# A polyphase up convolution: two of its four output blocks take their outer taps in one product, from a second, shifted copy of the image

## The chip, the cores and the metric

The kernel runs on one core of a Trainium2 chip, launched once. The metric is the device time of a launch in microseconds, the median of three runs. A core has TensorE (PE, with its weight loads shown apart as PEld), VectorE (DVE), ScalarE (ACT), GpSimd (POOL) and SyncE (SP, which here only issues DMA transfers). Each works through its own instructions in order and waits on semaphores for the others.

## The reference, cut to what matters

```
x = x + conv_block(group_norm(x))          # up-convolve, leaky relu, down-convolve
t = tokens(x)
t = t + causal_attention(layer_norm(t))
t = t + expert_choice_ffn(layer_norm(t))

def conv_block(x):                         # x is (16, 32, 32, 32), read as B, C, H, W
    x = (x + bias).reshape(B * C, 1, H, W) # every channel apart, one filter for all
    x = repeat(repeat(x, 2, axis=2), 2, axis=3)
    x = conv_same(x, up_filter)            # 12 x 12 taps
    x = leaky_relu(x, 0.2) * sqrt(2)
    x = conv_same(x, dn_filter)            # 12 x 12 taps
    return x[:, :, ::2, ::2]
```

The change touches the up convolution alone. Doubling an image and filtering it with twelve taps comes to seven taps on the image itself (three on either side) for each of the two output rows that an image row gives.

## The kernel before, in words

There are 16 images in four groups of four. An image lies on 128 partitions and 256 columns: partition 32r + c holds positions w = 4j + r of the first convolved axis (r is 0 to 3, j is 0 to 7) and position c of the second, and column 8h + j holds channel h. `x_all` holds a group of four images side by side in fp32; ACT's "image" makes the fp16 high part of it in `xin` and DVE's "image_low" the fp16 low part (L559, L713). Both work on a group in two pieces, `PIECES`: image 0, then images 1 to 3. `xin` has room for two groups.

The second axis is filtered by matrices built at the start: `UU` holds, for every partition and both fp16 parts, ten blocks of 128 filter columns. Partition block r has the seven taps in blocks 3 - r to 9 - r and noughts elsewhere (`filter_place`; two of the four are placed by SP's DMAs, one by ACT, one by DVE). Taken at block 4k - t + 6, all 128 partitions together give output position 4j + t from the input positions 4(j + k) + r. So an output block t needs k = 0, where all four partition blocks have taps, and neighbours k = -1 or 1 where some have: for t = 0 it is -1 (three of the four), for t = 1 it is -1 (r = 2 and 3) and 1 (r = 0), for t = 2 it is -1 (r = 3) and 1 (r = 0 and 1), for t = 3 it is 1 (three). That is ten filter matrices an image. Each is three matmuls (high x high, high x low, low x high), so an image takes 30. For k = 0 a matmul reads 256 columns in a row; for a neighbour it reads, in each of the 32 rows of eight, the seven columns that have one, and writes the other seven (`within`). The four output blocks t stand side by side in two banks of `psB`. ACT reads them from there through the leaky relu into `y`, POOL makes the low part, and the down convolution works in the same way with `DD`, also 30 matmuls, into `psA`.

The order of the work is one hand-made list, `EVENTS`: nine events ahead (`FIRST`), steps t from -9 on in which each entry of `STEP` takes its image or group, and a tail (`LAST`). Every engine goes through this list and does its own part of each event. An image's up product comes in the step 5 ahead of its softmax; "image_low" of groups 1, 2 and 3 comes in steps -1, 3 and 6, and the first up product of these groups in steps -1, 3 and 7. PE waits for `xin_ready` at the first two images of a group (L969). SP's own part is small: loads, two filter copies into `UU` (L435), the `yQ` copies of the softmax shift (two in every step, L443), the expert weights, the output.

## Time and profile before

| | |
|---|---|
| median of 3 runs | 402.37 us (402.27 to 402.54) |
| the profiled execution, first to last instruction | 400.3 us |
| PE busy, instructions | 348.1 us, 3046 matmuls |
| DVE, ACT, POOL busy | 306.9, 258.9, 239.5 us |
| matmuls of the up convolution | 480 |
| up product of image 4, 8, 12 starts at | 59.17, 125.71, 205.62 us |

The profiled execution is one run; its span leaves out what lies before the first and after the last instruction, and the difference to the median is 2.1 us. A PE interval of matmuls is the time from the start of one to that of the next; each lasts longer than that (273 ns), since they overlap. A step in the middle of the program lasts 17 to 24 us.

### The profile page before, as it was taken

What the parts mean: (1) busy time and instruction counts of PE and PEld (TensorE: products, weight loads), DVE (VectorE), ACT (ScalarE), POOL (GpSimd) and SP (SyncE); (2) the same over time, 40 slices, a digit from 0 to 9 for tenths busy, and PEclk for the clock granted to TensorE, in tenths of its full rate; (3) what the DMA queues carried; (4) which work ended last, traced back from release to release, by engine and by line L of the source; (5) the groups of instructions that cost most, each with busy time, mean ns of one, the idle gap of its engine ahead of it and who ended that gap; (6) DMA issues with size and microseconds to landing.
All of it is one profiled execution on the core that took longest, in us unless ns stands there. A gap on an engine that the chain in (4) does not pass through costs nothing.

```text
span 400.3 us, 7849 instructions
## 1 busy us (share of the span) xinstructions
PE 348.1 (87%) x3046; PEld 260.0 (65%) x3046; DVE 306.9 (77%) x558; ACT 258.9 (65%) x347; POOL 239.5 (60%) x141
## 2 busy tenths in 40 slices
PE   1299999999899999999599999999986887979775
PEld 1188867667687676757477677686764545646675
DVE  3777879777969878699769786986998995766621
ACT  1132453897987959698476788898696887832500
POOL 5234454386678798787635989756497975153000
PEclk9999999999999999999799999999998997998755
DMA  4810000000000000000000000000020000000311
GB/s 142 169 25 1 2 2 0 3 2 0 3 2 2 2 0 3 2 1 2 0 2 2 2 2 2 2 2 2 0 55 1 3 0 25 19 0 2 106 53 52
DMA packets 16193, 6.93 MB, mean 17 GB/s; under 512 B 6767, under 2 KB 16029, under 8 KB 16157
## 3 DMA queue, kind: packets, MB, share of 16 engines
q1 hardware_dynamic: 13440, 5.78, 5.5%
q10 hardware_dynamic: 2717, 0.66, 1.1%
q8 instruction: 24, 0.39, 0.4%
q14 instruction: 12, 0.10, 0.1%
HBM read 3.63 MB, written 2.11 MB: 14 GB/s over the span
## 4 chain that ended last, share of the span: by engine, by line
PE 57%; DVE 15%; ACT 10%; issue 9%; DMA 4%; POOL 3%; ACTq 1%; SPq 0%; DVEq 0%; POOLq 0%
PE psB L912 13%; PE psA L912 11%; PE psB L1028 5%; ACT Pp L602 5%; PE psA L1013 4%; PE psB L1049 4%; PE psA L1095 3%; DVE negmax L770 3%; PE psA L902 3%; PE psA L1057 3%; PE psA L1073 2%; DVE Pp L395 2%; DMA x_all<-in_x_dram 1%; POOL Pp L395 1%; DVE xin L713 1%
## 5 line engine op out<-in xcount | busy, mean ns | idle before, releaser
L395 POOL TENSOR_TENSOR Pp<-e,Pp 128x1024 f16<-128x1024 f32 x45 | 107.4, 2393 | 11.7 <-ACT Pp L602 11.5
L770 DVE TENSOR_REDUCE negmax<-psA 128x1 f32<-128x512 f32 (+7 forms) x128 | 90.7, 750 | 18.3 <-PE psA L1016 17.6
L601 ACT ACTIVATE e<-psB 128x1024 f32<-128x1024 f32 (+1 forms) x80 | 76.6, 957 | 9.9 <-PE psB L1031 4.6
L602 ACT ACTIVATE Pp<-psB 128x1024 f16<-128x1024 f32 (+1 forms) x80 | 76.8, 960 | 0.0
L912 PE MATMUL psB<-xin,UU 128*128 128x224 f16 (+1 forms) x480 | 56.3, 276 | 1.1 <-ACT Pp L602 0.6
L1013 PE MATMUL psA<-zK,yQ 128*128 128x512 f16 (+1 forms) x192 | 49.1, 339 | 9.1 <-DVE uT L790 4.9
L912 PE MATMUL psA<-y,DD 128*128 128x224 f16 (+1 forms) x480 | 55.1, 273 | 0.0
L1028 PE MATMUL psB<-yQ,zK 128*128 128x512 f16 (+1 forms) x192 | 49.1, 335 | 6.9 <-ACT Pp L602 3.5
L912 PEld LDWEIGHTS psB<-xin,UU 128*128 128x128 f16 x480 | 46.7, 99 | 9.8 <-ACT oT L606 1.5
L912 PEld LDWEIGHTS psA<-y,DD 128*128 128x128 f16 x480 | 46.8, 98 | 5.5
L481 POOL TENSOR_TENSOR zrstd<-zrstd,power 128x8 f32<-128x8 f32 x16 | 26.3, 1643 | 29.9 <-DVE zrstd L750 29.6
L503 POOL TENSOR_TENSOR y<-y 128x1024 f16<-128x1024 f32 x16 | 36.6, 2290 | 9.7 <-ACT y L566 9.7
L395 DVE TENSOR_TENSOR Pp<-e,Pp 128x1024 f16<-128x1024 f32 (+1 forms) x35 | 40.0, 1148 | 1.3 <-ACT Pp L602 1.3
L563 ACT ACTIVATE y<-psB 128x1024 f16<-128x1024 f32 x16 | 16.4, 1024 | 35.6 <-PE psB L912 35.6
L1049 PE MATMUL psB<-Pp,zV 128*64 128x128 f16 (+7 forms) x512 | 36.3, 293 | 1.4 <-DVE Pp L395 1.2
L1049 PEld LDWEIGHTS psB<-Pp,zV 128*64 128x64 f16 x512 | 24.7, 111 | 18.0 <-issue 5.4
L481 POOL TENSOR_TENSOR urstd<-urstd,power 128x16 f32<-128x16 f32 (+1 forms) x9 | 26.2, 2915 | 8.0 <-DVE urstd L816 7.7
L1028 PEld LDWEIGHTS psB<-yQ,zK 128*128 128x128 f16 x192 | 17.2, 100 | 20.9 <-ACT zV L583 5.5
L1031 PE MATMUL psB<-ident_b,mask_b 128*128 128x128 bf16 x128 | 28.3, 221 | 0.0
L511 POOL COPY z<-z 128x512 f16<-128x512 f16 x16 | 9.8, 610 | 29.9 <-DVE z L761 29.9
L1013 PEld LDWEIGHTS psA<-zK,yQ 128*128 128x128 f16 x192 | 17.2, 103 | 15.5 <-DVE uT L790 5.8
L1016 PE MATMUL psA<-mask_b,ident_b 128*128 128x128 bf16 x128 | 26.3, 225 | 0.0
(164 smaller groups left out, 602.6 us busy)
## 6 DMA issues: line engine op xcount, KB each, us to landing
x_all<-in_x_dram SPq DMA_DIRECT2D x4, 512.0 KB, 4.1
out_dram<-x_all SPq DMA_DIRECT2D x8, 256.0 KB, 2.3
yQ<-rows SPq DMA_DIRECT2D x32, 2.0 KB
Pp<-filter_tables ACTq DMA_DIRECT2D x4, 121.9 KB, 4.2
w_halves<-y SPq DMA_DIRECT2D x12, 32.0 KB, 1.8
cst<-shape_constants SPq DMA_DIRECT2D x1, 326.5 KB, 4.2
y<-in_L_ffn_weight_dram SPq DMA_DIRECT2D x4, 64.0 KB, 2.1
xin<-in_L_ffn_weight_dram SPq DMA_DIRECT2D x1, 256.0 KB, 3.5
```

Source lines behind the costliest of these rows:

```text
L395: return engine.tensor_tensor(Pp[:, n % 2, 1, o:o + N], e32[:, (NU * n + i) % 3, 0:N], Pp[:, n % 2, 0, o:o + N], ALU.subtract)
L481: return nc.gpsimd.tensor_tensor(v, v, power[:, 0:1].broadcast_to([P, n]), ALU.pow)
L503: nc.gpsimd.tensor_tensor(low, y32[:, :], high, ALU.subtract).then_inc(y_ready, 1)
L601: nc.scalar.activation(e32[:, m % 3, 0:N], slot(e)[:, 0:N], ACT.Exp)
L602: nc.scalar.activation(Pp[:, n % 2, 0, UOFF[e[2]]:UOFF[e[2]] + N], slot(e)[:, 0:N], ACT.Exp).then_inc(b_drained, 1)
L770: ins = nc.vector.tensor_reduce(negmax[:, n % 2, m - 1:m], s[:, at:at + P * m], X, ALU.max, negate=True)
L912: ins = nc.tensor.matmul(within(out_cols, -shift), m, within(v, shift), start=i == 0, stop=i == len(matrices) - 1)
L1013: ins = nc.tensor.matmul(s[:, lo:hi], yQ[:, n % 3, P * (m - 1):P * m], zK[:, n % 3, lo - at:hi - at], start=True, stop=not diagonal)
L1016: ins = nc.tensor.matmul(s[:, hi - P:hi], ident_b[:, :], mask_b[:, :], start=False, stop=True)
L1028: ins = nc.tensor.matmul(s[:, lo:hi], zK[:, n % 3, P * j:P * j + P], yQ[:, n % 3, P * j + lo - at:P * j + hi - at], start=True, stop=not d ...
L1031: ins = nc.tensor.matmul(s[:, lo:lo + P], mask_b[:, :], ident_b[:, :], start=False, stop=True)
L1049: ins = nc.tensor.matmul(rows, zV[:, n % 3, j, :], probs_j[:, :, :, C * odd:C * odd + C], start=j == 0 and part == 0, stop=j == KT - 1 and ...
```

## The change

The image parts no longer lie in rows of eight columns but in rows of nine (`ROW`), the first of which is zero: `img_all` takes the place of `xin`, and ACT's and DVE's writes and PE's reads of it go by rows of eight at a pitch of nine. POOL clears the zero columns once, at the start.

A second tensor `mixed`, with room for one group, holds the same image shifted by one column: partitions 0 to 63 (r = 0 and 1) have the column after, partitions 64 to 127 (r = 2 and 3) the column before; at a row's end they meet a zero column. SP fills it by DMA, SBUF to SBUF, in the event "image_low": for each of the two pieces, after DVE's part of it, two copies of 64 partitions. From the second group on SP first waits until the last up product of the group before is done.

With `mixed`, output blocks t = 1 and t = 2 take both their neighbours in one filter matrix of full width. The filter blocks for it are 9 and 8 of `UU`: r = 0 and 1 have their taps there already, r = 2 and 3 get theirs by two further small copies of SP at the start (`filter_wrap`), for which PE and ACT wait with the other two. So there are eight filter matrices an image, 24 matmuls. Their order is t = 0, 1, 3, 2, and at the first two images of a group PE waits for `mixed_ready` ahead of t = 1. The weights of the experts, which lay in `xin` and `w1_halves`, now lie in `img_all` and `mixed`. The pieces of the diff below are, in this order, of the tensors, of SP, of POOL, of DVE (ACT's write of the high part goes by the same rows) and of PE.

```diff
+ROW = JW + 1
+WIDE = GB * H * ROW + ROW + 1
-        xin = sb("xin", [P, 2, SLOT])
+        img_all = sb("img_all", [P, 2, 2, WIDE], F16)
+        mixed = sb("mixed", [P, 2, WIDE], F16)
...
+        def padded(v):
+            return v[:, 0:GB * H * ROW].rearrange("p (h j) -> p h j", j=ROW)[:, :, 1:ROW]
+        img = [[padded(img_all[:, i, j, :]) for j in range(2)] for i in range(2)]
+        img_mixed = [padded(mixed[:, j, :]) for j in range(2)]
...
+        def filter_wrap(r):
+            q, n = slice(C * r, C * r + C), r - 1
+            return (UU[q, :, SPAN - n:SPAN, :, :].rearrange("p i m q t -> p i (m q t)"),
+                    U_parts[q, :, 0:n, :, :].rearrange("p i m q t -> p i (m q t)"))
...
+            for r in (R - 2, R - 1):
+                place_to, place_from = filter_wrap(r)
+                sp.dma_start(place_to, place_from).then_inc(UU_ready, 16)
...
+                elif name == "image_low":
+                    if g == 0:
+                        sp.wait_ge(edges_zero, 1)
+                    else:
+                        sp.wait_ge(b_filled, BU["up", GB * g - 1] + 1)
+                    for i, piece in enumerate(PIECES):
+                        sp.wait_ge(xin_ready, 2 * g + 1 + i)
+                        lo, hi = ROW * image_rows(piece).start, ROW * image_rows(piece).stop
+                        for half, shift in ((slice(0, 2 * C), 1), (slice(2 * C, P), -1)):
+                            sp.dma_start(mixed[half, :, lo + 1:hi], img_all[half, g % 2, :, lo + 1 + shift:hi + shift]).then_inc(mixed_ready[i], 16)
...
+            nc.gpsimd.memset(img_edges, 0.0).then_inc(edges_zero, 1)
...
-                        nc.vector.tensor_tensor(img[n % 2][1][:, lo:hi], x_all[:, n, lo:hi], img[n % 2][0][:, lo:hi],
+                        of = image_rows((lo, hi))
+                        nc.vector.tensor_tensor(img[n % 2][1][:, of], x_all[:, n, lo:hi].rearrange("p (h j) -> p h j", j=JW), img[n % 2][0][:, of],
                                                 ALU.subtract).then_inc(xin_ready, 1)
...
                     if n == 0:
-                        pe.wait_ge(UU_ready, 16 * 2)
+                        pe.wait_ge(UU_ready, 16 * 4)
                         pe.wait_ge(UU_copied, 2)
-                    parts = [v[:, BC * (n % GB):BC * (n % GB) + BC] for v in img[n // GB % 2]]
-                    for t in range(R):
+                    of = slice(H * (n % GB), H * (n % GB) + H)
+                    parts = [v[:, of] for v in img[n // GB % 2]]
+                    both = [v[:, of] for v in img_mixed]
+                    for t, k in ((0, -1), (1, None), (3, 1), (2, None)):
+                        if n % GB <= 1 and t == 1:
+                            pe.wait_ge(mixed_ready[n % GB], 32 * (n // GB + 1))
                         ins = convolve(s[:, BC * t:BC * t + BC],
-                                       [(UU[:, i, R * k - t + NS - 1, :, :], parts[j], k) for k in (-1, 0, 1) if 0 <= R * k - t + NS - 1 < SPAN
+                                       [(UU[:, i, NS - 1 - t, :, :], parts[j], 0) for i, j in ((0, 0), (0, 1), (1, 0))] +
+                                       [(UU[:, i, R - t + NS - 1, :, :], both[j], 0) if k is None else (UU[:, i, R * k - t + NS - 1, :, :], parts[j], k)
                                         for i, j in ((0, 0), (0, 1), (1, 0))])
```

On PE the up product of image 0 stands so in the program before (output and operands, the columns that a matmul writes, how many alike, and what the first waits for):

```order
L912 MATMUL psB<-xin,UU 128x256 [waits UU_copied,UU_ready,xin_ready]
L912 MATMUL psB<-xin,UU 128x256 x2
L912 MATMUL psB<-xin,UU 128x32x7 x3
L912 MATMUL psB<-xin,UU 128x256 x3
L912 MATMUL psB<-xin,UU 128x32x7 x6
L912 MATMUL psB<-xin,UU 128x256 x3
L912 MATMUL psB<-xin,UU 128x32x7 x6
L912 MATMUL psB<-xin,UU 128x256 x3
L912 MATMUL psB<-xin,UU 128x32x7 x3
```

And so now:

```order
L952 MATMUL psB<-img_all,UU 128x256 [waits UU_copied,UU_ready,xin_ready]
L952 MATMUL psB<-img_all,UU 128x256 x2
L952 MATMUL psB<-img_all,UU 128x32x7 x3
L952 MATMUL psB<-img_all,UU 128x256 [waits mixed_ready0]
L952 MATMUL psB<-img_all,UU 128x256 x2
L952 MATMUL psB<-mixed,UU 128x256 x3
L952 MATMUL psB<-img_all,UU 128x256 x3
L952 MATMUL psB<-img_all,UU 128x32x7 x3
L952 MATMUL psB<-img_all,UU 128x256 x3
L952 MATMUL psB<-mixed,UU 128x256 x3
```

Twelve narrow matmuls have gone and six full ones on `mixed` have come, and a wait stands behind the first six.

On SP, before, from the filter copies on (the `yQ` copies are those of the softmax shift of images 0 and 1):

```order
L435 DMA UU<-Pp 32x2x896 [waits U_split,fills_ready]
L435 DMA UU<-Pp 32x2x896
L443 DMA yQ<-rows 1x8x128 [waits a_drained]
L443 DMA yQ<-rows 1x8x128
L443 DMA yQ<-rows 1x8x128 [waits a_drained]
```

And now, as far as the second group's first copies:

```order
L455 DMA UU<-Pp 32x2x896 [waits U_split,fills_ready]
L455 DMA UU<-Pp 32x2x896
L458 DMA UU<-Pp 32x2x128
L458 DMA UU<-Pp 32x2x256
L476 DMA mixed<-img_all 64x2x287 [waits xin_ready,edges_zero]
L476 DMA mixed<-img_all 64x2x287
L476 DMA mixed<-img_all 64x2x863 [waits xin_ready]
L476 DMA mixed<-img_all 64x2x863
L476 DMA mixed<-img_all 64x2x287 [waits xin_ready,b_filled]
L476 DMA mixed<-img_all 64x2x287
```

Two filter copies and eight copies into `mixed` have come ahead of the first `yQ` copy; groups 2 and 3 have four each further on.

## Rows read from the trace of the kernel before

**Rows 1.** The page: busy time and share by engine; the chain's costliest lines.

```profile
PE 348.1 (87%) x3046; PEld 260.0 (65%) x3046; DVE 306.9 (77%) x558; ACT 258.9 (65%) x347; POOL 239.5 (60%) x141
...
PE psB L912 13%; PE psA L912 11%; PE psB L1028 5%; ACT Pp L602 5%; PE psA L1013 4%; PE psB L1049 4%; PE psA L1095 3%; DVE negmax L770 3%; PE psA L902 3%; PE psA L1057 3%; PE psA L1073 2%; DVE Pp L395 2%; DMA x_all<-in_x_dram 1%; POOL Pp L395 1%; DVE xin L713 1%
```

**Rows 2.** Stretches: length, then busy us (instructions) of PE, PEld, DVE, ACT, POOL, clock, DMA.

```profile
26.45:59.17 32.72, 31.58 (x281) 26.91 (x282) 26.82 (x75) 15.36 (x23) 15.98 (x11) 1.00 0.00 1
59.17:125.71 66.54, 63.20 (x608) 47.76 (x607) 54.76 (x91) 51.55 (x71) 43.16 (x26) 1.00 0.01 2
125.71:205.63 79.92, 73.95 (x675) 54.42 (x674) 67.94 (x105) 62.05 (x85) 61.16 (x34) 0.96 0.01 2
205.63:266.82 61.19, 60.01 (x556) 44.62 (x555) 50.40 (x85) 47.41 (x65) 48.09 (x26) 1.00 0.01 2
```

**Rows 3.** Waits of PE from 26.45 to 266.8: us, times, longest.

```profile
PE psA L1013 <- DVE uT L790: 4.1, 1, 4.1
```

**Rows 4.** The chain that ended last, 14 to 80: start, us, what.

```profile
29.15 3.28 PE psB L912 x30
...
36.81 0.46 PE psB L990 x4
...
38.69 1.66 POOL zrstd L481
...
69.17 1.75 DMA yQ<-rows
```

**Rows 5.** Groups by shape, PE, whole run: count, busy us, mean ns, idle before.

```profile
L912 PE MATMUL psA<-y,DD 128*128 128x224 f16 x288 | 34.2, 273 | 0.0
...
L912 PE MATMUL psA<-y,DD 128*128 128x256 f16 x192 | 23.6, 273 | 0.0
```

**Rows 6.** DVE busy in one stretch: length, busy us (instructions), clock, DMA.

```profile
172.10:195.90 23.80, 23.46 (x32) 0.98 0.00 1
```

**Rows 7.** Longest waits of ACT, whole run.

```profile
ACT y L563 <- PE psB L912: 35.6, 16, 4.1
```

**Rows 8.** Instructions in order of time on SP: start, us, what.

```profile
18.74 1.40 SPq L435 DMA_DIRECT2D UU<-Pp  x2
...
68.35 1.49 SPq L443 DMA_DIRECT2D yQ<-rows  x2
...
132.71 1.31 SPq L443 DMA_DIRECT2D yQ<-rows  x2
```

**Rows 9.** DMA issues: count, KB each, median us from issue to landing.

```profile
UU<-Pp SPq DMA_DIRECT2D x2, 112.0 KB, 2.3
```

**Rows 10.** Instructions in order of time on PE and DVE, alike ones merged.

```profile
21.90 4.55 PE L912 MATMUL psB<-xin,UU 128*128 128x256 f16 x30
...
58.53 1.28 DVE L713 TENSOR_TENSOR xin<-x_all,xin 128x256 f16<-128x256 f32 x2
...
59.17 3.45 PE L912 MATMUL psB<-xin,UU 128*128 128x256 f16 x30
...
124.52 1.29 DVE L713 TENSOR_TENSOR xin<-x_all,xin 128x256 f16<-128x256 f32 x2
...
125.71 3.44 PE L912 MATMUL psB<-xin,UU 128*128 128x256 f16 x30
...
190.20 4.81 DVE L713 TENSOR_TENSOR xin<-x_all,xin 128x256 f16<-128x256 f32 x2
...
195.96 0.93 PE L1013 MATMUL psA<-zK,yQ 128*128 128x512 f16 x2 [4.08 <-DVE uT L790]
...
205.62 3.44 PE L912 MATMUL psB<-xin,UU 128*128 128x256 f16 x30
```

**Rows 11.** Line L713 alone: shortest, median, longest ns, first and last start.

```profile
L713 DVE TENSOR_TENSOR xin<-x_all,xin x8: 411/952/2871, 20.9 to 192.1; 128x256 f16<-128x256 f32 x4, 128x768 f16<-128x768 f32 x4
```

**Rows 12.** Stretches, PE alone: length, busy us (instructions), granted clock, DMA.

```profile
100.70:101.95 1.25, 0.00 (x1) 1.00 0.02 7
...
195.96:201.47 5.51, 5.51 (x30) 0.50 0.00 0
```

More of the change, by code:

```diff
@@ L310, in hybrid_kernel, with image_rows @@
         U_parts = early[:, 4096:4096 + NS * P].bitcast(F16).rearrange("p (i m q t) -> p i m q t", i=2, m=NS, q=2)
-        img = [[xin[:, i, :].bitcast(F16)[:, SLOT * j:SLOT * j + SLOT] for j in range(2)] for i in range(2)]
+        def padded(v):
+            return v[:, 0:GB * H * ROW].rearrange("p (h j) -> p h j", j=ROW)[:, :, 1:ROW]
+        img = [[padded(img_all[:, i, j, :]) for j in range(2)] for i in range(2)]
+        img_mixed = [padded(mixed[:, j, :]) for j in range(2)]
+        img_edges = img_all[:, :, :, 0:WIDE - 1].rearrange("p i j (h c) -> p (i j) h c", c=ROW)[:, :, :, 0]
+        def image_rows(piece):
+            lo, hi = piece
+            return slice(lo // JW, hi // JW)
         y_parts = [[y[:, i, :].bitcast(F16)[:, SLOT * j:SLOT * j + SLOT] for j in range(2)] for i in range(2)]
@@ L355, in hybrid_kernel @@
         xin_sum, xin_high, xin_ready = sem("xin_sum"), sem("xin_high"), sem("xin_ready")
+        edges_zero, mixed_ready = sem("edges_zero"), [sem(f"mixed_ready{i}") for i in range(2)]
         y_ready = sem("y_ready")
@@ L558, in _ @@
                         act.wait_ge(xin_sum, 2 * n + 1 + i)
[L559 removed]
+                        nc.scalar.activation(img[n % 2][0][:, image_rows((lo, hi))], x_all[:, n, lo:hi].rearrange("p (h j) -> p h j", j=JW),
+                                             ACT.Copy).then_inc(xin_high, 1)
                 if name == "up":
@@ L594, in _ @@
                     if n == 0:
-                        act.wait_ge(UU_ready, 16 * 2)
+                        act.wait_ge(UU_ready, 16 * 4)
                         act.wait_ge(UU_copied, 2)
@@ L905, in within, with by_row @@
             def within(v, shift):
-                return v.rearrange("p (h j) -> p h j", j=JW)[:, :, max(0, shift):JW + min(0, shift)]
+                return v[:, :, max(0, shift):JW + min(0, shift)]
+            def by_row(v):
+                return v.rearrange("p (h j) -> p h j", j=JW)
             def convolve(out_cols, matrices):
-                for i, (m, v, shift) in enumerate(sorted(matrices, key=lambda a: a[2] != 0)):
-                    ins = nc.tensor.matmul(within(out_cols, -shift), m, within(v, shift), start=i == 0, stop=i == len(matrices) - 1)
+                for i, (m, v, shift) in enumerate(matrices):
+                    ins = nc.tensor.matmul(within(by_row(out_cols), -shift), m, within(v, shift), start=i == 0, stop=i == len(matrices) - 1)
                 return ins
```

8 lines of the change are left out of this document (3 added, 5 removed).

## The prediction

> **What bounds the kernel now.** First the page, for shares: TensorE (PE) is busy 87% of a span of 400.3 us and carries 57% of the chain that ended last, and the line of the two convolutions, L912, is its largest entry, 13% of it for the up products (psB) and 11% for the down products (psA) [rows 1]. A mean share hides stages, so next the busy times by stretch: from the end of image 0's up product (26.45) to the end of image 15's (266.8) PE is idle in only 11.6 of 240 us [rows 2], and the waits of that stretch show one large gap, 4.1 us for DVE's `uT` [rows 3]. So PE is the bound where up products stand, and PE time taken from there should mostly come off the end. After 266.8 no up product runs; a gain or a loss made before is just carried along.
>
> **What an up matmul costs.** In the chain an up product takes 3.28 us for 30 matmuls, 109 ns each [rows 4]. Does the narrow shape (224 columns, 32 rows of seven) cost less than the full one (256)? Each of the 16 down products has both, and a group's busy time ends with about 0.16 us of overlap (273 ns less 109). Full: (23.6 - 16 x 0.27) / 176 = 110 ns. Narrow: (34.2 - 16 x 0.27) / 272 = 110 ns [rows 5]. A row of seven costs as much as one of eight, though half of the narrow matmuls start their rows one fp16 element off. So a matmul is worth 109 ns in either shape.
>
> **What is removed.** Per image, 30 up matmuls become 24, so 6 x 0.109 = 0.655 us of PE, 10.5 us over 16 images. Twelve of the 18 narrow ones go, six full ones come (the mixed ones), and all moving operands are now read from rows of eight at a pitch of nine. No row of before shows such a read. Nearest is the row of seven at a pitch of eight, at an element offset or none, at no extra cost per row beyond its eight slots: I take 109 ns. Below that is excluded: 256 contiguous columns take 109. Above, the bound is one line per element slot: one more slot per row is 109 / 8 = 13.6 ns a matmul (122.6), three more 150, and twice the time 218.
>
> How much of 0.655 reaches the end? The chain leaves two up products out. Around image 2's it goes from PE's products at 36.81 over POOL at 38.69 [rows 4]; that product's saving I put at nothing. Before the 4.1 us gap DVE is busy for 23.46 of 23.80 us, through image 11's up product and up to its `uT` [rows 6], so PE would only arrive earlier at that gap; nothing either. Images 0, 4 and 8 are counted below. For the other eleven I take 0.9, since PE is nearly full and the engine that follows, ACT's `y`, waits for the product every time (35.6 us, 16 times) [rows 7]: 11 x 0.655 x 0.9 = **-6.5 us**. Bounds: 0.6 of it (-4.3) and all of it with images 2 and 11 (-8.5).
>
> **What is added: a wait for a copy.** For each group of four images DVE's `image_low` releases SP, SP issues two copies for the first image and two for the other three, and PE now waits for them before its second output block (t = 1), that is, after six matmuls. Queued behind it on PE are the 18 other up matmuls and then the scores and the down product; ACT's `y` waits for them. What a copy takes: an issue holds SP 0.70 us (1.40 for two), a 112 KB one lands 2.3 us after its issue began, a small one of `yQ` 1.75 [rows 4, 8, 9]. The first copies hold 64 x 2 x 287 x 2 bytes = 73 KB: I take 2.0 us, and 1.75 to 2.3 as bounds.
> - Group 1: the first piece of `image_low` is done at 58.53 + 0.41 = 58.94 (0.41 is the shortest of its eight, [rows 11]) and image 4's product starts at 59.17 [rows 10], at its wait by 59.83. The second copy is issued at 59.64 and lands at 61.65. PE stalls 1.8 us, less 0.655 saved: **+1.15** (0.9 to 1.45).
> - Group 2: done at 124.52 + 0.41 = 124.93, product at 125.71 [rows 10], at its wait by 126.37; the second copy is issued at 125.63 and lands at 127.65. Stall 1.25, net **+0.6** (0.35 to 0.9).
> - Group 3: done at 190.20 + 4.81 = 195.0, product at 205.62 [rows 10]: the copy is hidden by 10 us. The copies for images 1, 5, 9 and 13 are issued next and have a whole image's step to land in.
> - Group 0: SP issues two more filter copies after those at 18.74 to 20.14 [rows 8], the last at 20.85; small ones, so landing at 22.6 to 23.2, and image 0's product starts at 22.8 and not 21.90. The mixed copies are issued at 21.5 and 22.2 and land at 24.2. That product took 4.55 us where later ones take 3.45 [rows 10], so its first ten or so matmuls ran at about half rate: six of them take 1.3 us, to 24.1, hence no stall to speak of. The other 18 take 2.0 to 3.8, ending at 26.2 to 28.3 where it was 26.45: **+0.6** (-0.25 to +1.85). PE is nearly full behind it [rows 2], so it is carried.
>
> On SP nothing is late: behind the copies stand the `yQ` copies, which start at 68.35 after group 1's and at 132.71 after group 2's [rows 8], some 5 us after the last issue there. The image operations of ACT, POOL's extra fill and DVE's two keep their counts; with rows at a pitch of nine DVE's first piece could at worst double, +0.4 at images 4 and 8 each. POOL's fill comes at the start, where POOL goes on to wait for image 0's statistics.
>
> **Sum.** -6.5 + 1.15 + 0.6 + 0.6 = -4.15 us against the profiled span of 400.3. What lies around the span, 2.1 us to the median of 402.37, does not change: **398.2 us**. Its own range: all gains and least stalls, -8.5 + 1.0 = 394.9; least gains and greatest stalls, -4.3 + 4.2 + 0.8 = 403.1.
>
> **Rivals.**
> 1. *Padded rows are read slower* (could end on the slow side). Place: 18 of 24 matmuls of every image. At nine slots a row the saving is 0.655 - 18 x 0.0136 = 0.41 us an image: 11 x 0.41 x 0.9 = -4.1, stalls 2.35 + 3 x 0.245 = 3.1, so 401.4. With g the extra ns a matmul, the sum -6.5 + 0.18 g + 2.35 + 0.054 g is nought at g = 18: from about 127 ns a matmul on, the change loses. At 11 slots (150 ns) it is +5.4, 407.8; at twice the time 13 x 1.31 + 8.2 = +25, 427. For it: rows of seven are charged eight slots, so reads or writes are counted in lumps. Against it: an odd start costs a row of seven nothing [rows 5].
>  The Trainium skill has a rule that bears on this: "SBUF — State Buffer", section "Door 1: The DMA port swizzle", says that SBUF is read in lines of 16 bytes, that repeated hits in a line run at full rate and that each crossing to a new line pays. Rows of eight at 18 bytes straddle two lines in 28 of 32 cases. If the line is kept from row to row, 36 lines stand against 32, at seven hits or more each, and it would stay at 398.2; if each row fetches its own, 60 lines, close to the doubled case. No row here shows which.
> 2. *The stalls cost the clock.* After the 4.1 us gap PE's granted clock was 0.50 for 5.5 us (1.2 GHz), half of which, 2.7 us, is lost; after a 1.25 us gap it stayed 1.00 [rows 12]. If stalls of 1.8 and 1.25 us act like the long one, +5.4: 403.6. The short gap speaks against it.
> 3. *PE is not what limits.* If DVE, POOL and the chains between them take up all but 0.4 of the gain, -2.9 + 2.35: 401.8. PE's few idle us speak against it.
>
> **How the numbers follow.** Forecast 0.60; rival 1 at nine slots 0.13, dearer 0.12; rival 2 0.10; rival 3 0.05. The range 394.8 to 404.5 holds the forecast's own, the mild case of rival 1 and rivals 2 and 3, and leaves out the dear rows. About 0.2% is what a measurement can tell. Faster by more: most of the forecast, half of rival 1's mild case, little of the rest, 0.67. Within: 0.12. Slower: 0.21.
>
> **What would show it.** Right: an up product of 24 matmuls in some 2.62 us where no copy is awaited; images 4 and 8 with a break of 1 to 2 us after six matmuls, ended by the DMA of `mixed`; image 12 with none; steps some 0.6 us shorter. Wrong: matmuls on `img_all` or `mixed` further apart than 115 ns; a granted clock below 1.00 behind the breaks; PE gaps that grow by what the products lost.

## The result: slower, by one part in a hundred

The changed kernel takes 406.47 us (406.22 to 406.52, four runs), the kernel before on the same chip 402.32 (401.72 to 402.54): ratio 1.0097, 95% interval 1.0063 to 1.0131. Forecast were 398.2, so the sign was wrong and the time lies outside the range. In the experiments below runs of one kernel can spread by 10 us and more, the longer ones at a lower mean granted clock, and the ratios rest on the runs within 1.5% of the fastest of the same kernel.

First the page and the waits of PE between images 0 and 15, which answer to [rows 1] and [rows 3]:

```profile
PE 345.0 (85%) x2950; PEld 251.5 (62%) x2950; DVE 310.6 (77%) x558; ACT 258.9 (64%) x347; POOL 241.6 (60%) x142
...
PE psA L952 10%; PE psB L952 9%; PE psB L1073 5%; ACT Pp L637 5%; PE psA L1058 4%; PE psB L1094 4%; PE psA L1102 3%; PE psA L1140 3%; DVE negmax L806 3%; PE psA L1118 2%; PE psA L938 2%; DVE Pp L409 2%; DMA mixed<-img_all 2%; DVE img_all L749 1%; ACT e L636 1%
```

```profile
PE psA L1058 <- DVE uT L826: 4.2, 1, 4.2
PE psB L952 <- DMA mixed<-img_all: 3.9, 3, 1.9
```

PE's busy time fell by 3 us only, though 96 matmuls of 109 ns (10.5 us) went. The up products' share of the chain fell from 13% to 9%, and the copies stand there with 2%. The three waits for them are those of images 0, 4 and 8 (0.28, 1.88 and 1.75 us); the prediction had the last two and no stall to speak of at image 0. Image 4 in order of time on PE (start, us, what; in brackets the idle time before and what ended it), and the clock behind it and behind image 8's wait (stretch, its length, PE busy with instructions, granted clock, DMA), which answer to [rows 10] and [rows 12]:

```profile
62.44 0.87 PE L952 MATMUL psB<-img_all,UU 128*128 128x256 f16 x6
65.19 0.54 PE L952 MATMUL psB<-img_all,UU 128*128 128x256 f16 x3 [1.88 <-DMA mixed<-img_all]
65.57 0.53 PE L952 MATMUL psB<-mixed,UU 128*128 128x256 f16 x3
65.94 1.87 PE L952 MATMUL psB<-img_all,UU 128*128 128x256 f16 x9
```

```profile
65.19:68.30 3.11, 3.11 (x19) 0.67 0.49 124
68.30:70.00 1.70, 1.70 (x11) 0.59 0.00 0
...
133.20:135.60 2.40, 2.39 (x19) 1.00 0.59 156
```

After six matmuls PE stands still for 1.88 us; the first six behind the break are still quick, and from 66.26 to 69.68 the granted clock is at 0.50 (1.2 GHz), so that matmuls and scores there take twice their time. Image 8's wait is this row, and behind it the clock stays at 1.00:

```profile
133.21 0.54 PE L952 MATMUL psB<-img_all,UU 128*128 128x256 f16 x3 [1.75 <-DMA mixed<-img_all]
```

An up product without a wait, image 7's:

```profile
113.30 1.24 PE L952 MATMUL psB<-img_all,UU 128*128 128x256 f16 x9
...
114.37 0.53 PE L952 MATMUL psB<-mixed,UU 128*128 128x256 f16 x3
114.74 1.23 PE L952 MATMUL psB<-img_all,UU 128*128 128x256 f16 x9
...
115.80 0.53 PE L952 MATMUL psB<-mixed,UU 128*128 128x256 f16 x3
```

Three full matmuls from 114.37 to 114.74 are 123 ns each. The first nine (six full ones, three narrow) take 1.07 us. Over the whole trace a full matmul is 122 ns from its start to the next one's, a narrow one 111; in the kernel before both are 109. The whole product lasts 3.04 us where it was 3.45 [rows 10]: 0.41 saved and not 0.655.

And a place that the prediction had passed over, the start: first DVE in the kernel before, then DVE and POOL in the changed one.

```profile
5.63 0.34 DVE L654 COPY pads<-dnrow 32x12 f32<-32x12 f32 x1 [5.63 <-DMA dnrow<-in_L_conv_dn_filter_dram]
```

```profile
5.62 2.67 DVE L689 COPY pads<-dnrow 32x12 f32<-32x12 f32 x1 [5.62 <-DMA dnrow<-in_L_conv_dn_filter_dram]
5.71 2.65 DVE L691 CAST ident_b<-cst 128x128 bf16<-128x128 f32 x1
```

```profile
5.90 2.36 POOL L511 MEMSET img_all<- 128x516 f16 x1
```

Two small operations of DVE, 0.34 and 0.32 us in the kernel before, run until POOL's new fill of the zero columns ends at 8.26. DVE's first sum of the filter chain starts at 16.04 where it was 13.97, and SP's first filter copy into `UU` at 20.81 where it was 18.74, both 2.07 us later. Image 0's product starts 2.93 us later, at 24.83: PE now waits for the wrapped filter rows too, which landed at 24.74.

How far the changed kernel is behind the one before, in us, at the start and the end of up products: image 0's end +3.36, image 4's start +3.28, image 5's start +6.12, image 8's start +4.88, image 8's end +6.40, image 12's end +4.66, image 15's end +3.44, the end of the span +4.41.

### The profile page after: what moved, and what is told of

It is laid out like the page before. It is cut to its first block, busy times and chain, and to the rows that moved or that the text cites. A ratio compares the mean times of both kernels' runs of the same rounds, so it can differ in the third digit from the quotient of the medians.

```text
span 404.7 us, 7680 instructions
## 1 busy us (share of the span) xinstructions
PE 345.0 (85%) x2950; PEld 251.5 (62%) x2950; DVE 310.6 (77%) x558; ACT 258.9 (64%) x347; POOL 241.6 (60%) x142
## 4 chain that ended last, share of the span: by engine, by line
PE 51%; DVE 20%; ACT 10%; issue 10%; DMA 5%; POOL 2%; SPq 1%; ACTq 1%; DVEq 0%; POOLq 0%
PE psA L952 10%; PE psB L952 9%; PE psB L1073 5%; ACT Pp L637 5%; PE psA L1058 4%; PE psB L1094 4%; PE psA L1102 3%; PE psA L1140 3%; DVE negmax L806 3%; PE psA L1118 2%; PE psA L938 2%; DVE Pp L409 2%; DMA mixed<-img_all 2%; DVE img_all L749 1%; ACT e L636 1%
## 5 line engine op out<-in xcount | busy, mean ns | idle before, releaser
L952 PE MATMUL psB<-img_all,UU 128*128 128x256 f16 (+1 forms) x288 | 41.9, 291 | 6.1 <-DMA mixed<-img_all 3.9
L537 POOL TENSOR_TENSOR y<-y 128x1024 f16<-128x1024 f32 x16 | 36.6, 2286 | 10.5 <-ACT y L601 10.5
L952 PEld LDWEIGHTS psB<-img_all,UU 128*128 128x128 f16 x288 | 27.9, 100 | 16.0 <-DMA mixed<-img_all 5.0
## 6 DMA issues: line engine op xcount, KB each, us to landing
mixed<-img_all SPq DMA_DIRECT2D x8, 215.8 KB, 3.3
mixed<-img_all SPq DMA_DIRECT2D x8, 71.8 KB, 2.2
```

The costliest lines, as they stand in the source:

```text
L537: nc.gpsimd.tensor_tensor(low, y32[:, :], high, ALU.subtract).then_inc(y_ready, 1)
L952: ins = nc.tensor.matmul(within(by_row(out_cols), -shift), m, within(v, shift), start=i == 0, stop=i == len(matrices) - 1)
```

## Experiments

Two things had to be told apart: what the added work costs where it stands (the fill, the padded rows, the copies), and whether PE time taken away arrives at the end at all. Each time below is the median of the runs, with the lowest and highest. Beside it stands the end of image 15's up product ("up 15") in the profiled run, since the change does nothing behind it; a profiled run is one run, and not always a middle one. In the kernel before up 15 ends at 266.8, in the changed one 270.2.

### The fill

The changed kernel with POOL's fill behind DVE's first casts (e1), and the kernel before with such a fill alone (e12):

```diff
+            pool.wait_ge(masks_ready, 3)
             nc.gpsimd.memset(img_edges, 0.0).then_inc(edges_zero, 1)
```

```diff
             nc.gpsimd.memset(pooled[:, :, :], 1.0).then_inc(fills_ready, 1)
+            nc.gpsimd.memset(xin[:, :, :].rearrange("p i n -> p (i n)").bitcast(F16).rearrange("p (n c) -> p n c", c=8)[:, :, 0], 0.0)
```

> The changed kernel with one edit: POOL's fill of the zero columns waits until DVE has made its first three casts. Theory (the fill, 2.36 us on POOL at 5.90, holds up DVE's 0.34 us copy of the reversed filter, which takes 2.67 us, and with it the whole filter chain): DVE's copy is back at 0.34 us, the first filter sum starts near 13.97 and not 16.04, and the kernel takes 406.5 - 2.1 = 404.4 us. Rival (the filter DMAs only happened to land late in that run): the copy and the sum stay where they are or move at random, 406.5 us.

> The kernel before with one strided fill more at the place where the changed kernel has it, 512 elements a partition in steps of 16 bytes, and nothing else. Theory (the fill holds up VectorE's copies that run beside it): the copy of the reversed row and the first cast take 2 us or more in place of 0.3 and less, up 0 starts 2 us later, 404.3. Rival (it was the four transfers, or the order of the start): 402.3.

Measured: e1 404.46 us (404.4 foreseen; 402.09 to 412.84, ten runs), ratio to the kernel before 1.0033 (1.0006 to 1.006); up 15 ends at 268.0. DVE at the start in e1, then DVE in e12:

```profile
5.50 0.48 DVE L690 COPY pads<-dnrow 32x12 f32<-32x12 f32 x1 [5.50 <-DMA dnrow<-in_L_conv_dn_filter_dram]
5.58 0.47 DVE L692 CAST ident_b<-cst 128x128 bf16<-128x128 f32 x1
```

```profile
5.35 2.93 DVE L655 COPY pads<-dnrow 32x12 f32<-32x12 f32 x1 [5.35 <-DMA dnrow<-in_L_conv_dn_filter_dram]
5.43 2.92 DVE L657 CAST ident_b<-cst 128x128 bf16<-128x128 f32 x1
```

The fill takes 2.37 us in e1 too, but nothing waits for it. In e12 nothing is new but the fill, and image 0's product starts 2.0 us later and ends 2.8 later (one run, 409.92, with the clock at half for longer behind up 15, so its time says little). The 2 us are the fill's. The Trainium skill, "SBUF — State Buffer", section "SBUF: two separate sides", says that a DVE operation in a mode that takes two ports and a GpSimd operation share a pair of ports as an exclusive lock, and that whichever starts first holds off the other for its whole instruction. These rows agree in that 0.34 us becomes 2.67, until the fill ends; in which mode DVE's copy runs, no row shows.

### The rows

The kernel before with padded rows alone, all 30 matmuls kept, written and read as in the changed kernel, with no copy and no fill (e2), and e1 with a pitch of ten, data from the third column on (e3):

```diff
-        xin = sb("xin", [P, 2, SLOT])
+        img_all = sb("img_all", [P, 2, 2, WIDE], F16)
```

```diff
-ROW = JW + 1
-WIDE = GB * H * ROW + ROW + 1
+ROW = 10
+LEAD = 2
+WIDE = GB * H * ROW + ROW + 2
...
-            return v[:, 0:GB * H * ROW].rearrange("p (h j) -> p h j", j=ROW)[:, :, 1:ROW]
+            return v[:, 0:GB * H * ROW].rearrange("p (h j) -> p h j", j=ROW)[:, :, LEAD:LEAD + JW]
```

> The kernel before with one edit: the image parts lie in rows at a pitch of nine; 30 matmuls an image, no copy, no wait, no fill. Theory (a row of eight at a pitch of nine is charged one slot more): the 12 full matmuls of an image stand 122.5 ns apart, the 18 narrow ones 109 as before; 12 x 13.5 = 0.16 us an image, 2.6 us in all, nearly all of it on the path: 404.7 us. Rival (only the mixed tensor or its DMA slows the reads): all at 109 ns, 402.3 us.

> As e1, with rows at a pitch of ten and the eight columns starting at an even one, so every row starts on four bytes. One look at the interval of full matmuls tells three readings of the 122.5 ns at a pitch of nine apart. Words of four bytes (half of the rows of nine begin on an odd element and touch five words): back to 109 ns, 24 matmuls in 2.62 us and about 404.4 - 3.9 = 400.5 us. A fixed slot for each row that does not join the next: 122.5 ns, 404.4 us. Everything between the first and the last column is read, gaps too: 320 slots, 136 ns, 408.3 us.

Measured: e2 410.56 us (406.28 to 414.69, four runs), ratio 1.0143 (1.0012 to 1.0274); up 15 ends at 270.8, and behind it PE is at half clock for longer than before, so the time is above the 404.7 foreseen. e3 404.87 (one run); up 15 ends at 267.1. The same up product, image 7's, in e2 and then in e3:

```profile
109.46 3.64 PE L929 MATMUL psB<-img_all,UU 128*128 128x256 f16 x30
```

```profile
109.70 1.15 PE L954 MATMUL psB<-img_all,UU 128*128 128x256 f16 x9
...
110.68 0.49 PE L954 MATMUL psB<-mixed,UU 128*128 128x256 f16 x3
111.01 1.15 PE L954 MATMUL psB<-img_all,UU 128*128 128x256 f16 x9
...
111.99 0.49 PE L954 MATMUL psB<-mixed,UU 128*128 128x256 f16 x3
```

In e2 the product is 0.19 us longer than before, in 16 images 3.1 us of the 4.0 that up 15 is late; full matmuls are 122 ns apart, narrow ones 111. In e3 all are 109 ns apart (0.33 us for three of `mixed`). So no fixed charge for a row shows, and a read of rows with gaps costs nothing by itself. What fits both is a count of 4-byte words. At a pitch of nine every other row of eight begins on an odd fp16 element and touches five words in place of four, 144 for 128 in a matmul, and 109 x 144 / 128 = 122.6. A row of seven touches four either way. At a pitch of ten all rows begin on an even element. The 16-byte lines of the Trainium skill ("SBUF — State Buffer", section "Door 1: The DMA port swizzle") do not: rows of 16 bytes at a pitch of 20 cross from line to line in 24 of 32 cases, at 18 in 28, and at 20 no charge is seen.

But e3's time is that of the fixed slot, a reading that the 109 ns rule out. Part of the gain went at image 8: its wait became 2.10 us, and now the clock fell behind it.

```profile
129.66:133.41 3.75, 3.75 (x19) 0.56 0.45 110
```

### The waits for the copies

Three ways around them: the copies made by DVE itself into rows of eight (e5; `mixed` at a pitch of eight, POOL clears it, filter wraps by DVE, blocks in the order 0, 3, 1, 2), the blocks at a pitch of ten in that order (e9), the image operations moved half a step forward (e10).

```diff
+                        for half in (slice(0, 2 * C), slice(2 * C, P)):
+                            copy_to, copy_from = shifted_copy(n % 2, half, slice(lo // JW, hi // JW))
+                            ins = nc.vector.tensor_copy(copy_to, copy_from)
```

```diff
-                    for t, k in ((0, -1), (1, None), (3, 1), (2, None)):
+                    for t, k in ((0, -1), (3, 1), (1, None), (2, None)):
```

```diff
-STEP = [batch(1, "score", 2), once(-1, "image_low", 1), batch(3, "z_rstd"), once(3, "image_low", 2),
+STEP = [batch(1, "score", 2), batch(3, "z_rstd"),
...
-        group(6, "logit_exp"), batch(5, "up"), once(13, "w1", 0), group(7, "wT"), batch(0, "prob", 2),
-        once(2, "image", 2), once(6, "image", 3), once(1, "gn_var", 2), group(3, "mean", 0), once(18, "mean", 3, 1),
+        group(6, "logit_exp"), batch(5, "up"), once(-2, "image", 1), once(13, "w1", 0), group(7, "wT"), batch(0, "prob", 2),
+        once(2, "image_low", 2), once(6, "image", 3), once(1, "gn_var", 2), group(3, "mean", 0), once(18, "mean", 3, 1),
...
-        batch(4, "down"), batch(1, "zV"), once(-2, "image", 1), batch(0, "low", 2), once(-3, "small", 2),
+        batch(4, "down"), batch(1, "zV"), once(-2, "image_low", 1), once(1, "image", 2), batch(0, "low", 2), once(-3, "small", 2),
```

> The same 24 matmuls, with the three suspected costs taken out: the image parts and the shifted copy lie in dense rows of eight; DVE makes the shifted copy itself right after its low part (two copies of 64 partitions for each piece; its zero columns are filled once, after DVE's first casts); DVE also makes the two small filter copies; the output blocks are taken in the order 0, 3, 1, 2. Theory (the saving of 0.655 us an image is real and was eaten by padded rows, waits for the DMA and POOL's fill): all up matmuls 109 ns apart, 2.62 us a product, no break at images 4 and 8; images 1 to 3 carry nothing, twelve others do: 402.3 - 7.9 = 394.4 us. Rival (PE does not limit, DVE does, and gets some 1 to 2 us more in each group): 402 us or more.

> The kernel at a pitch of ten with the blocks taken in the order 0, 3, 1, 2, so that twelve matmuls in place of six stand ahead of the wait for the copy. Theory (a break costs its own length and, where it lets the clock fall, about 1.5 us more): the breaks of 1.9 to 2.1 us at images 4 and 8 become 1.3 to 1.5, image 0's goes: 0.65 us less three times where the clock falls all the same: 402.9; where it no longer falls, 401.4. Rival (the copy lands later by as much, because what it waits for follows PE): no change, 404.9.

> The kernel at a pitch of ten with the image parts of groups 1 and 2 made about half a step earlier (their entries moved in the table of steps: image 1 behind the up product of its step, image_low 1 where image 1 stood; image 2 and image_low 2 moved forward in the same way), so that the copies are issued before the up products of images 4 and 8 begin. Theory (late copies make the breaks): images 4 and 8 start as before and take 2.8 us without a break; image 0's wait of 0.8 us stays: 402.3 + 0.8 - 5.8 - 1.3 = 396.0, up to 1 us more for what ACT and DVE now do earlier. Rival (the steps moved forward delay the attention of the step they moved into by as much, 2 x 2 us): 400 or more.

Measured: e5 416.07 us (415.04 to 416.6), ratio 1.0355 (1.0305 to 1.0406), up 15 at 271.3. e9 404.51 (402.29 to 405.91, ten runs), ratio 1.0018 (0.997 to 1.0065), up 15 at 264.5. e10 411.1 (408.6 to 412.2, four runs), ratio 1.0168 (1.0045 to 1.029), up 15 at 267.6.

In e5 the products take 2.79 us with no break, and PE waits for DVE instead. DVE's copies, and PE's wait for `uT`:

```profile
126.39 0.65 DVE L742 COPY mixed<-xin 64x448 f16<-64x448 f16 x2
...
196.25 4.18 DVE L742 COPY mixed<-xin 64x448 f16<-64x448 f16 x2
```

```profile
203.80 0.93 PE L1047 MATMUL psA<-zK,yQ 128*128 128x512 f16 x2 [8.14 <-DVE uT L819]
```

Two copies of 448 columns take 0.65 us, and 4.18 where POOL is at work beside them. In a stretch that DVE fills [rows 6] the 4.1 us gap became 8.1. The rival held, DVE has no room there. That is not all of e5's loss: at up 15 it is 4.5 us behind, and 9.2 more are lost behind it, with PE at half clock for 34.1 us (table below).

In e9 twelve matmuls stand ahead of the wait. At image 8:

```profile
126.36 1.48 PE L954 MATMUL psB<-img_all,UU 128*128 128x256 f16 x12
129.28 0.50 PE L954 MATMUL psB<-img_all,UU 128*128 128x256 f16 x3 [1.44 <-DMA mixed<-img_all]
```

1.44 us for 2.10, shorter by six matmuls, and the clock behind it is 1.00 where e3 had 0.56. Up 15 ends 2.6 us earlier than in e3; the copies did not move along with PE. The median of the ten runs, 404.51, is the rival's time all the same; the profiled run is the shortest of them.

In e10 the products of images 4 and 8 have no break. But ACT's and DVE's operations now stand ahead of the attention's in their queues, and PE waits there:

```profile
60.57 0.52 PE L1060 MATMUL psA<-zK,yQ 128*128 128x512 f16 x2 [2.52 <-DVE negmax L808]
```

Image 4's product starts 4.7 us later than before, where e3's started 1.4 later; a wait of 2.94 us for ACT at 107.3 does it again. The wait was exchanged for another, as the rival had it. At up 15 this leaves e10 0.9 us behind; as in e5, 9.2 us more are lost behind it.

### The waits undone

Images 0, 4 and 8 keep their 30 matmuls on the image, so that nothing waits for a first copy, and image 0 no longer for the wrapped filter rows; POOL's fill comes late as in e1; at a pitch of ten (e7) and of nine (e8), and with image 12 as well (e13, pitch of nine). Blocks 8 and 9 of `UU`, which now hold wrapped rows, are read over 64 partitions there.

```diff
+                    if n % GB == 0 and n < B - GB:
+                        for t in range(R):
+                            outer = [(UU[0:2 * C if R * k - t + NS - 1 >= SPAN - 2 else P, i, R * k - t + NS - 1, :, :],
+                                      parts[j][0:2 * C if R * k - t + NS - 1 >= SPAN - 2 else P], k)
+                                     for k in (-1, 1) if 0 <= R * k - t + NS - 1 < SPAN for i, j in ((0, 0), (0, 1), (1, 0))]
```

> The kernel of the late fill at a pitch of ten, but images 0, 4 and 8 take their 30 matmuls on the images themselves as before (the two outer blocks that hold a wrapped half are read over their first 64 partitions), so that up 0, 4 and 8 wait for no copy and up 0 for no wrapped filter rows; copies of first pieces are left out for groups 0 to 2. Theory (the added time is what the copies' breaks cost, with the clock that falls behind them): no break at images 4 and 8, 109 ns a matmul, and the three stretches carry what they carried in the run at a pitch of ten without its breaks: up 5 to 8 0.61 us an image, up 9 to 12 0.43, up 12 to 15 0.66, in sum -5.8 us against before: 396.5, with 1.7 more or less for how long the clock stands at half in the last 70 us. Rival (PE does not set the end any more, so matmuls taken away come back as waits elsewhere): 400 or more.

> The same with a pitch of nine. Theory (rows of eight at a pitch of nine cost nine slots, 122.5 ns): 13 images save 0.41 us in place of 0.65, three pay 0.19, and what is carried is 4.2 - 0.5 = 3.7 us: 398.6. Rival (the pitch does not matter once the breaks are gone): the same time as at ten.

> The kernel that keeps the 30 matmuls for images 0, 4 and 8, at a pitch of nine, with image 12 treated in the same way, so that no first piece is copied at all: 12 images at 24 matmuls, 4 at 30. Theory: 0.6 us of TensorE's time more than with image 12 changed, and two transfers fewer beside the break of 4.1 us at 192: 399.0 to 399.7 where the clock behind up 15 is that of the kernel before. Rival (what is left of the lead goes where the clock is granted): 402 or more.

Measured: e7 405.24 us (403.27 to 406.28, ten runs), ratio 1.007 (1.0043 to 1.0098), up 15 at 261.7. e8 403.34 (399.06 to 411.57, ten runs), ratio 0.9953 (0.989 to 1.0015), up 15 at 263.8. e13 403.31 (402.59 to 408.91, twelve runs), ratio 1.0032 (1.0002 to 1.0062), up 15 at 265.2.

At up 15 the theory holds: e7 is 5.1 us ahead of before (5.8 foreseen), e8 3.0 (3.7). At the end e7's profiled run, the longest of its ten, is 4.2 us behind; e8's, one of its two shortest, arrives 3.0 us ahead (3.7 foreseen), but its other runs take up to 411.57. e13 is 1.6 us ahead at up 15, and its time is the rival's. No term of the prediction can lose e7's 9 us where the two programs have the same instructions. So the gain alone was measured, the kernel before with six matmuls of each up product left out:

```diff
-                                       [(UU[:, i, R * k - t + NS - 1, :, :], parts[j], k) for k in (-1, 0, 1) if 0 <= R * k - t + NS - 1 < SPAN
+                                       [(UU[:, i, R * k - t + NS - 1, :, :], parts[j], k) for k in (-1, 0, 1) if 0 <= R * k - t + NS - 1 < SPAN and not (t in (1, 2) and k == -1)
```

> The kernel before with six of the 30 matmuls of each up product left out (the products of the row ahead in blocks 1 and 2), and nothing else: part of the result is missing. It is the change's gain without any of its costs. Theory (the matmuls taken away are time only as far as TensorE's clock stays where it was; with fewer of them the clock is granted at half for longer, as in the run that kept images 0, 4 and 8 at a pitch of ten: up product 15 ended 5.3 us earlier than before, and the end came 4.2 us later): up product 15 ends 5 to 8 us earlier, the time is 398 to 405, and the time from there to the end is longer than the 133.5 us of before. Rival (that run lost its lead to something of the padding, the copies or the queues): 394 to 397, with 133 to 135 us from the end of up 15 to the end.

Measured: ten runs, 403.37 us (394.53 to 404.52). The ratio, 0.9896 (0.9853 to 0.9939), rests on the four shortest, 394.53 to 400.09; the other six take 402.98 to 404.52, which is no gain. The profiled run is one of the six (404.35). In it up 15 ends at 259.9, 6.9 us earlier, and the rest takes 142.7 us in place of 133.5. Its second stretch behind up 15, from 18.5 us on (length, PE busy with instructions, granted clock, DMA):

```profile
278.38:289.88 11.50, 11.28 (x81) 0.70 0.09 23
```

So the bare gain is there at up 15, and the theory held: it is lost behind it in most runs, without any padding, copy or queue that is new, and kept in some.

### The clock behind up 15

The stretches behind up 15 in the kernel before, and then in e7 (from up 15's end: 18.5 us, 11.5, 25 and 51; length, PE busy with instructions, granted clock, DMA):

```profile
266.77:285.27 18.50, 16.70 (x162) 1.00 0.01 1
285.27:296.77 11.50, 11.21 (x106) 1.00 0.19 41
296.77:321.77 25.00, 18.62 (x174) 0.93 0.03 5
321.77:372.77 51.00, 43.36 (x328) 0.90 0.06 17
```

```profile
261.67:280.17 18.50, 16.71 (x162) 1.00 0.00 1
280.17:291.67 11.50, 11.28 (x81) 0.70 0.09 25
291.67:316.67 25.00, 20.20 (x170) 0.86 0.07 12
316.67:367.67 51.00, 42.52 (x322) 0.81 0.04 9
```

In the first 18.5 us both do the same work at full clock. In the next 11.5 before does 106 matmuls, e7 81: from 280.43 to 287.26 its clock is at half, and from there on more often than before. Ahead of it stand two breaks of PE, 0.81 us at 268.9 and 0.98 us at 276.9, both waits for a bank of PSUM that DVE still reads (the two rows below); the kernel before has the same two (0.81 and 0.99 us) without a fall.

```profile
269.73 0.55 PE L1074 MATMUL psA<-zK,yQ 128*128 128x512 f16 x2 [0.81 <-DVE uT L832]
...
277.86 1.17 PE L944 MATMUL psA<-cst,xF_all 64*128 64x64 f32 x8 [0.98 <-DVE yQ L807]
```

They were filled with matmuls whose result is overwritten, in a bank that is free by then (e14; e15 is the kernel before with the same two fills, e17 is e8 with them); then a third break of 2.35 us at 303.4 was filled too (e16), and two more that e16's trace shows, 1.54 and 1.77 us at 323.7 and 326.4 (e19). e18 and e20 are the kernel before with three and with five fills.

```diff
+FILL_AHEAD = {("score", 12, 1): (("zK", 13), 3), ("wT", 1): (("prob", 11, 2), 4)}
...
+                if e in FILL_AHEAD:
+                    home, count = FILL_AHEAD[e]
+                    pe.wait_ge(a_drained if home in A else b_drained, PLACES[home][2] + 1)
+                    keep_busy(slot(home)[:, 0:BANK], count)
```

```diff
+FILL_AHEAD = {("score", 12, 1): (("zK", 13), 3), ("wT", 1): (("prob", 11, 2), 4), ("prob", 12, 4): (("score", 14, 1), 10), ("prob", 14, 2): (("shift", 15), 6), ("prob", 14, 3): (("proj", 3, 0), 7)}
```

> The kernel that keeps 30 matmuls for images 0, 4 and 8, at a pitch of ten, with two breaks of TensorE behind up product 15 filled with matmuls whose result is overwritten: three of 512 columns ahead of the wait of 0.81 us at 268.9, four ahead of the wait of 0.98 us at 276.9 (each into a slot of PSUM that is free by then). Theory (those breaks let the granted clock fall at 280.4, and the lead of 5.1 us that the matmuls taken away have by the end of up 15 is lost behind that): no stretch at half clock within 30 us behind up 15, 133.5 to 136.1 us from there to the end, 397.0 to 399.6. Rival (the clock falls whatever TensorE does there, or the lead is lost in waits for other engines): 403 to 406 as without the fills, with 139 us or more behind up 15.

> The kernel before with the same two fills. Theory: the runs of the kernel before that take 408 to 411 are those in which the clock falls there; with the fills they go, the others stay at 402.3: no run above 405. Rival (fills do nothing for that): the same two groups of runs as before, or all of them 1 us longer, where the fills end later than the waits did.

> The same as the first with one more fill, ten matmuls of 512 columns ahead of the wait of 2.35 us at 303.4, behind which the clock falls in every trace so far. Theory: that stretch of 3.4 to 6.8 us at half clock goes too, 1.2 us or more less than with two fills: 395.5 to 398.5. Rival (the wait there ends earlier in most runs, so the fill holds back what follows): 0 to 1 us more than with two fills.

> The kernel that keeps 30 matmuls for images 0, 4 and 8, at a pitch of nine, with the two fills. Theory: its three groups of runs (399, 401.7 to 403.6, 409 to 411.6) shrink to the first two: 399 to 402. Rival: the three groups stay.

> The kernel before with the three fills, so that what they bring by themselves is told from what the change brings with them. Theory (with the fills the matmuls taken away arrive at the end): this kernel takes 400.5 to 402, and the one with the change, the pitch of ten and the same fills (399.6) is faster by what it is ahead at the end of up 15, less what the clock does later. Rival (the gain is the fills' alone): 399.6 here too.

> The kernel with three fills (pitch of ten, 30 matmuls kept for images 0, 4 and 8) with two more, ahead of the waits of 1.54 and 1.77 us at 323.7 and 326.4: six and seven matmuls of 512 columns into slots that are free by then. Theory: the stretch of 10.2 us at half clock that began at 327.4 becomes shorter, 1 to 3 us less than with three: 396.5 to 398.6. Rival (the fills end later than the waits, or the clock falls behind the next break all the same): 399.3 or more.

> The kernel before with all five fills. Theory: what the change, its pitch of ten and the 30 matmuls kept for three images bring is the difference to the kernel with five fills: 3 to 6 us, so 400 to 402 here. Rival (fills make all of it): less than 1 us apart.

Measured on a chip on which the kernel before itself spread from 401.54 to 411.11, so that the times are compared with one another: e14 403.77 (403.54 to 404.25), e15 407.49 (401.67 to 408.53), e16 399.62 (399.31 to 401.59), e17 402.75 (399.42 to 406.45). On another: e18 401.99 (401.41 to 405.7), ratio 0.9995 (0.9962 to 1.0029); **e19 395.59 (393.96 to 398.42, six runs), ratio 0.9836 (0.9775 to 0.9897)**; e20 401.64 (399.25 to 403.32, twelve runs), ratio 0.998 (0.9952 to 1.0009). The same stretches in e14 (the second and third) and in e19 (all four):

```profile
280.55:292.05 11.50, 11.21 (x104) 1.00 0.21 45
292.05:317.05 25.00, 19.46 (x174) 0.86 0.01 3
```

```profile
262.60:281.10 18.50, 18.16 (x167) 1.00 0.01 1
281.10:292.60 11.50, 11.21 (x104) 1.00 0.21 45
292.60:317.60 25.00, 19.95 (x186) 1.00 0.02 3
317.60:368.60 51.00, 45.41 (x342) 0.93 0.07 19
```

With two fills the fall that e7's trace has 18.8 us behind up 15 is not in e14's, and the next one, at 301, stands at the break of 2.6 us there. Yet e14's time is the rival's, and e7's own four shortest runs are just like its four (403.27 to 403.86 against 403.54 to 404.25, all at a mean clock of 0.926), so whether the two fills did anything is not shown. With three and five fills every run (399.31 to 401.59, and 393.96 to 398.42) is shorter than any of e7's, which were taken on another chip; the shortest runs of the kernel before on the three, 401.51, 401.54 and 401.23, hardly differ. With five the clock holds through the third stretch. The traces in one table (us; the time at half clock is counted to 27.5 us before the end, since every trace ends at half; e15's and e17's have the numbers of before in the last two columns):

| kernel | up 15 ends | at half clock behind it | from there to the end |
|---|---|---|---|
| before | 266.8 | 13.7 | 133.5 |
| changed | 270.2 | 17.1 | 134.5 |
| e1 | 268.0 | 17.1 | 134.9 |
| e2 | 270.8 | 20.5 | 136.1 |
| e3 | 267.1 | 20.5 | 136.0 |
| e5 | 271.3 | 34.1 | 142.7 |
| e7 | 261.7 | 37.6 | 142.8 |
| e8 | 263.8 | 13.7 | 133.5 |
| e9 | 264.5 | 20.5 | 136.0 |
| e10 | 267.6 | 34.1 | 142.7 |
| e11 | 259.9 | 34.2 | 142.7 |
| e12 | 268.3 | 27.3 | 139.6 |
| e13 | 265.2 | 20.5 | 136.0 |
| e14 (e7, two fills) | 262.1 | 27.3 | 139.6 |
| e16 (three) | 261.0 | 19.0 | 136.7 |
| e19 (five) | 262.6 | 6.8 | 133.1 |
| e18 (before, three) | 266.5 | 10.2 | 133.5 |
| e20 (before, five) | 267.9 | 6.6 | 132.6 |

The last two columns go together, whatever stands ahead; e12, which is the kernel before but for one fill at the start, has 27.3 us at half clock, so a long time at half clock is not the change's alone. The fills are worth little to the kernel before (e20, no difference that shows) and much to e7 (405.24 us without, 395.59 with five). Against each other, with the same five fills, the change without its three faults (the early fill, the pitch of nine, the waits for first copies) is worth 401.64 - 395.59 = 6.05 us between the medians, and the longest of e19's six runs, 398.42, is shorter than the shortest of e20's twelve, 399.25. Among e14 to e17, the expectations on e15 and e17 held by half: the longest times went, times of 406 to 408 stayed.

## Why the prediction was wrong, point by point

The terms, as the prediction put them and as the trace of the changed kernel has them (us, later is +):

| term | predicted | measured |
|---|---|---|
| start and image 0 | +0.6 | +3.36 |
| image 4 | +1.15 | +2.84 |
| image 8 | +0.6 | +1.52 |
| the other images | -6.5 | -4.28 |
| behind up 15 | 0 | +0.97 |
| sum | -4.15 | +4.41 |

- **"POOL's extra fill comes at the start, where POOL goes on to wait" failed.** The step asked what POOL had to do next and not what ran on DVE beside it. Cost 2.07 us (e1, e12). The wrapped filter rows came as predicted once this is taken off: the product starts at 24.83, and 22.8 was foreseen. The other 0.7 is image 0's product itself, 4.98 us long, within the bounds given for it but longer than the 4.3 that the +0.6 takes: some fifteen of its matmuls stood 0.21 us apart in place of ten, and 0.28 us are a wait for `mixed`.
- **"I take 109 ns" failed in size**, and with it rival 1 at nine slots (122.6) is what happened, 122 measured, 0.41 us an image as worked out there. The reason given for 109, that an odd start costs a row of seven nothing [rows 5], was true and no evidence: seven elements touch four words from an odd start as from an even one, eight do not. This is worth 2.4 us of the 8.6 that the sum is off (11 x 0.9 x 0.245), and 0.25 more at each of images 4 and 8. The doubled case did not come.
- **The waits were right in place and length at image 4** (1.88 us, 1.8 predicted) and 0.5 to 0.6 short at image 8 (1.75 by its row, 1.25 predicted): the copy landed 2.23 us after its issue where 2.0 was taken, and DVE's part ended 0.44 ahead of the product's start and not 0.78. Image 12's copies landed at 200.8, ten us ahead of need, as predicted.
- **Rival 2, the clock, came at image 4 and not at image 8.** It cost there about 1.0 us up to 68.30 (0.33 of 3.11) and 0.7 behind (0.41 of 1.70), of which 0.3 reach image 5: less than the 2.7 taken from the long gap. In e3 it fell at image 8. A break of some 2 us may or may not bring it; e9's of 1.44 did not in that trace.
- **The share that is carried was about right** in sum (4.28 of 11 x 0.41 = 4.5 here). That is in part luck. Images 1 to 3 carried nothing (+3.36 to +3.28), where only image 2 was put at nothing; image 11, also put at nothing, carried its 0.41 in full (+5.58 at its start, +5.18 at its end, +5.06 at image 12's start), and in the chain that was said to leave two up products out, only image 2's is missing. With the whole saving (e11) 6.9 of 10.5 us arrive at up 15, two thirds.
- **Rival 3, that PE is not what limits, fell** for the stretch up to up 15: e11 is 6.9 us ahead there and e7 5.1. At the end the lead arrives in each run of e19 and in four of e11's ten.
- **"A gain or a loss made before is just carried along" failed**, though it costs the changed kernel only 0.97 us. The rest of the program takes 133 to 143 us for the same instructions, with how long the clock is at half. In the profiled runs of e7 and e11 this took all of the gain. With three and five breaks filled the lead arrives, so the breaks have a part in it; for the two short ones alone (e14) that is not shown. Why one run has a fall behind a break and another, with the same break, has none stays open: the kernel before has e7's two short breaks without a fall in its trace.

DVE's first piece was not slower for its padded rows (0.42 us, 0.41 before), and SP's queue made nothing late, as predicted.

## What to carry to other kernels

Before a layout is padded, count the 4-byte words that each row touches from its start, and try padding fp16 rows by an even number of elements: here that alone was 109 against 122 ns a matmul. A small fill on GpSimd is to be costed by what VectorE does in the same microseconds, and a copy that is to replace matmuls must be issued before the consumer starts, or the first consumers keep the old form. Time taken out of TensorE is only worth what the granted clock leaves of it: look at the breaks that stay behind, and try filling them, before calling such a change a loss; and look at all runs, since one trace can be the best or the worst of ten.

## What the runs showed of the hardware that was not expected

- A fill of 516 single fp16 elements at a pitch of nine takes POOL 2.36 us, about as long as one of 2560 in a row (2.22); at a pitch of ten, in pairs, 1032 elements took 1.04 (e3). A DVE copy of 32 x 12 fp32 elements beside the first took 2.67, and 0.34 in the kernel before.
- DVE's copies of 64 x 448 fp16 elements took 0.32 us each alone and some 2.1 each beside POOL's work (e5), where each ends within 0.2 us of the end of a POOL instruction, as the copy at the start does.
- Copies from SBUF to SBUF on SP's queue: 71.8 KB landed 2.2 us after the issue, 215.8 KB 3.3 us.
- Five waits of PE filled with matmuls for nothing (e19): six runs of 393.96 to 398.42 us at a mean clock of 0.941 to 0.956, where e7's ten take 403.27 to 406.28 at 0.914 to 0.926.
